# A graph layer over edge tiles of 128: the row loads of targets and types joined, and the split table staged from other addresses with its stores counted in two parts

## The diff under test

A row of 256 targets, or types, comes in one DMA whose rows overlap in the source, where two DMAs of 128 elements a row brought it; the first tile has 6 loads and not 8, the later ones 3 and not 5. The staging area of the split `x` begins at column XS0 = 924 of `agg` and not at 0, so that its first three pieces lie in the region of even pairs and the fourth and the remainder in the other. The stores count on two semaphores: ScalarE's first evacuation waits for three of them, its evacuation of chunk 32 for the other two and for the root products; GpSimd waits for all five as before. The third `xT` buffer moves to the head of `agg`, and root blocks from number 6 on take turns on two buffers.

```diff
--- before.py
+++ after.py
@@ -103,7 +103,7 @@
         return min(2 * GC, NCH - p * 2 * GC)
 
     def row_loads(t):
-        return 8 + 5 * t if t < NTL - 1 else 8 + 5 * (NTL - 2) + 7
+        return 6 + 3 * t if t < NTL - 1 else 6 + 3 * (NTL - 2) + 7
 
     with ExitStack() as ctx:
         def sb(name, shape, dt):
@@ -171,16 +171,20 @@
         (T_B, T_NEXT, T_B65, T_LAST, T_BG, T_OFF, T_LASTG, T_OFF2, T_RISE) = range(9)
 
         XST = (XT + 1) * 2 * F
-        pieces = agg[:, 0:XST].rearrange("p (t f) -> p t f", f=2 * F)
-        stage = agg[:, 0:XST].bitcast(F32R).rearrange("p (t f) -> p t f", f=2 * F)
-        xnat = agg[:, XST:XST + (XT + 1) * F].rearrange("p (t f) -> p t f", f=F)
-        assert XST + (XT + 1) * F <= 2 * PREG and XST >= PREG
-        rest = agg[:, XST + (XT + 1) * F:2 * PREG]
+        XS0 = PREG - 3 * XPIECE * 2 * F
+        XN0 = XS0 + XST
+        XN1 = XN0 + (XT + 1) * F
+        assert XS0 >= 512 and XN0 >= PREG and XN1 + 512 <= 2 * PREG
+        pieces = agg[:, XS0:XN0].rearrange("p (t f) -> p t f", f=2 * F)
+        stage = agg[:, XS0:XN0].bitcast(F32R).rearrange("p (t f) -> p t f", f=2 * F)
+        xnat = agg[:, XN0:XN1].rearrange("p (t f) -> p t f", f=F)
+        rest = agg[:, XN1:2 * PREG]
+        head = agg[:, 0:XS0]
 
         WLO = R - RING
         first_x = wsb[:, WLO * F:R * F].rearrange("p (c f) -> p c f", f=F)
 
-        xTs = [xT, rest[:, 0:512], rest[:, 512:1024]]
+        xTs = [xT, rest[:, 0:512], head[:, 0:512]]
 
         xin = agg[:, PREG:PREG + NT * P].rearrange("p (t f) -> p t f", f=F)
         oo = [agg[:, PREG + (NT + s * BG) * P:PREG + (NT + (s + 1) * BG) * P].rearrange("p (t f) -> p t f", f=F)
@@ -235,6 +239,7 @@
         hi_rdy = sem("hi_rdy")
         lo_rdy = sem("lo_rdy")
         tab_out = sem("tab_out")
+        tab_rest = sem("tab_rest")
         srcf_rdy = sem("srcf_rdy")
         src_ps = sem("src_ps")
         src_rdy = sem("src_rdy")
@@ -305,6 +310,9 @@
 
         block = ctx.enter_context(nc.Block())
 
+        def root_x(b):
+            return xTs[b % NXT if b < UP else b % 2]
+
         def root_bank(b):
             return (ps[b % NXT], ps[NXT + b % NXT]) if b < UP else (tb[0], tb[1])
 
@@ -361,17 +369,19 @@
                 def rows(vec, lo, hi):
                     return vec[lo:hi].rearrange("(c e) -> c e", e=P)
 
+                def spans(vec, lo, m):
+                    return bass.AP(tensor=vec.tensor, offset=vec.offset + lo, ap=[[P, m], [1, HW]])
+
                 if t == 0:
                     sp.dma_start(dend[:], dst[E - 1:E].rearrange("(a e) -> a e", a=1).to_broadcast([P, 1])).then_inc(rows_in, 16)
                 if t < NTL - 1:
                     sp.dma_start(srcr[:], rows(src, a, a + n)).then_inc(rows_in, 16)
                     for tile, vec in ((dsth, dst), (eth, et)):
                         if t == 0:
-                            sp.dma_start(tile[0:1, HALO:P], vec[0:HALO].rearrange("(a e) -> a e", a=1)).then_inc(rows_in, 16)
-                            sp.dma_start(tile[1:TC, 0:P], rows(vec, HALO, n - HALO)).then_inc(rows_in, 16)
+                            sp.dma_start(tile[0:1, HALO:HW], vec[0:HW - HALO].rearrange("(a e) -> a e", a=1)).then_inc(rows_in, 16)
+                            sp.dma_start(tile[1:TC, :], spans(vec, P - HALO, TC - 1)).then_inc(rows_in, 16)
                         else:
-                            sp.dma_start(tile[:, 0:P], rows(vec, a - HALO, a - HALO + n)).then_inc(rows_in, 16)
-                        sp.dma_start(tile[:, P:HW], rows(vec, a + HALO, a + HALO + n)).then_inc(rows_in, 16)
+                            sp.dma_start(tile[:], spans(vec, a - HALO, TC)).then_inc(rows_in, 16)
                     return
 
                 m = NR - 1
@@ -379,8 +389,8 @@
                 sp.dma_start(srcr[0:m, :], rows(src, a, b)).then_inc(rows_in, 16)
                 sp.dma_start(srcr[m:m + 1, 0:ELAST], src[b:E].rearrange("(a e) -> a e", a=1)).then_inc(rows_in, 16)
                 for tile, vec in ((dsth, dst), (eth, et)):
-                    sp.dma_start(tile[0:NR, 0:P], rows(vec, a - HALO, E)).then_inc(rows_in, 16)
-                    sp.dma_start(tile[0:m, P:HW], rows(vec, a + HALO, E)).then_inc(rows_in, 16)
+                    sp.dma_start(tile[0:m, :], spans(vec, a - HALO, m)).then_inc(rows_in, 16)
+                    sp.dma_start(tile[m:NR, 0:P], rows(vec, b - HALO, E)).then_inc(rows_in, 16)
                 sp.dma_start(dsth[m:m + 1, P:HW], dpad[0:1, :]).then_inc(rows_in, 16)
 
             sp.wait_ge(cleared, 3)
@@ -401,9 +411,9 @@
                 if q < 4:
                     lo, hi = q * XPIECE, (q + 1) * XPIECE
                     sp.dma_start(xtab[0:XT * P, :].rearrange("(p t) f -> p t f", t=XT)[:, lo:hi, :],
-                                 pieces[:, lo:hi, :]).then_inc(tab_out, 16)
+                                 pieces[:, lo:hi, :]).then_inc(tab_out if q < 3 else tab_rest, 16)
                 else:
-                    sp.dma_start(xtab[XT * P:N, :], pieces[0:NREM, XT, :]).then_inc(tab_out, 16)
+                    sp.dma_start(xtab[XT * P:N, :], pieces[0:NREM, XT, :]).then_inc(tab_rest, 16)
             sp.dma_start(wsb[:, 0:WLO * F].rearrange("p (r f) -> p r f", f=F),
                          w_rel[0:WLO].rearrange("r p f -> p r f")).then_inc(w_in, 16)
 
@@ -492,13 +502,15 @@
             nc.gpsimd.iota(iota3[:], [[IW, 3], [1, IW + 1]], base=0, channel_multiplier=0,
                            allow_small_or_imprecise_dtypes=True).then_inc(consts, 1)
             nc.gpsimd.memset(rest, 0.0).then_inc(consts, 1)
+            nc.gpsimd.memset(head, 0.0).then_inc(consts, 1)
 
             pool.wait_ge(src_rdy, 1)
             for c in range(RING):
                 pool.indirect_dma_start(
                     out=first_x[:, c, :], out_offset=None, in_=x,
                     in_offset=bass.IndirectOffsetOnAxis(ap=srcT[0][:, c:c + 1], axis=0)).then_inc(gath[c], 16)
-            pool.wait_ge(tab_out, 16 * 5)
+            pool.wait_ge(tab_out, 16 * 3)
+            pool.wait_ge(tab_rest, 16 * 2)
             for c in range(RING, NCH):
                 t, k = c // TC, c % TC
                 if k == 0:
@@ -589,7 +601,7 @@
                 if b > UP:
                     pe.wait_ge(root_h, b - UP)
                 pe.wait_ge(root_xT, b + 1)
-                nc.tensor.matmul(root_bank(b)[1][:, 0:n * P], wsum[:], xTs[b % NXT][:, 0:n * P], start=True,
+                nc.tensor.matmul(root_bank(b)[1][:, 0:n * P], wsum[:], root_x(b)[:, 0:n * P], start=True,
                                  stop=True).then_inc(root_ps, 1)
 
             def aggregate(c):
@@ -748,9 +760,11 @@
             def root_copy(b):
                 n = 4 if b < NROOT - 1 else 1
                 act.wait_ge(root_tr, b + 1)
-                if b >= NXT:
+                if NXT <= b < UP:
                     act.wait_ge(root_ps, b - NXT + 1)
-                nc.scalar.activation(xTs[b % NXT][:, 0:n * P], root_bank(b)[0][:, 0:n * P], ACT.Copy).then_inc(root_xT, 1)
+                if b >= UP:
+                    act.wait_ge(root_ps, b - 1)
+                nc.scalar.activation(root_x(b)[:, 0:n * P], root_bank(b)[0][:, 0:n * P], ACT.Copy).then_inc(root_xT, 1)
 
             def root_up(b):
                 act.wait_ge(root_ps, b + 1)
@@ -769,7 +783,7 @@
             act.wait_ge(cleared, 3)
             for q in range(5):
                 split(q)
-            act.wait_ge(consts, 10)
+            act.wait_ge(consts, 11)
             root_copy(0)
             root_copy(1)
             first_rows(0)
@@ -788,7 +802,7 @@
             root_up(5)
             for c in range(4, HI_AHEAD):
                 first_rows(c)
-            act.wait_ge(tab_out, 16 * 5)
+            act.wait_ge(tab_out, 16 * 3)
             offs = ()
             for c in range(NCH):
                 t, k = c // TC, c % TC
@@ -798,6 +812,8 @@
                     offs = registers(offrow[t % 2][0:1, k:k + 4], ENG.Activation, WIN - 1)
                 if c == 2 * GC:
                     act.wait_ge(root_tr, NROOT)
+                    act.wait_ge(root_ps, NROOT)
+                    act.wait_ge(tab_rest, 16 * 2)
                 evacuate(c, offs[c % 4])
                 if c + HI_AHEAD < RING:
                     first_rows(c + HI_AHEAD)
```

## The program it belongs to

```python
seg  = dst * R + edge_type                       # R = 65
sums = segment_sum(x[src], seg, N * R)           # N = 6250
agg  = (sums / maximum(cnt, 1.0)).reshape(N, R, 128)
h = einsum('nri,rio->no', agg, W_rel) + x @ W_root + bias + x @ W_res + b_res
h = relu((h - mean(h, 0)) * rsqrt(var(h, 0) + EPS) * gamma + beta)
out = layernorm(x + h)
```

## Where the time went without the edit

| | |
|---|---|
| time, median of 3 (lowest, highest) | 2438.36 us (2437.49, 2438.68) |
| profiled execution: its time, its span | 2439.0 us, 2437.3 us |
| granted TensorE clock, mean | 0.927 |
| busy: PE, PEld, DVE, ACT, POOL | 85%, 79%, 55%, 60%, 61% |
| chain that ended last | PE 71%, ACT 11%, issue 9% |
| share of the 16 DMA engines, queues 0 and 1 | 37.3%, 3.6% |

### Profiler output for the unedited kernel

How to read it: one execution, slowest core, us unless ns; L and a number is a source line. 1 busy time by engine, 2 the same in 40 slices (tenths; PEclk the granted TensorE clock), 3 DMA queues, 4 the chain that set the end, 5 groups by cost and what they waited for, 6 DMA issues and landing times.

```text
span 2437.3 us, 38048 instructions
## 1 busy us (share of the span) xinstructions
PE 2064.7 (85%) x13298; PEld 1935.4 (79%) x13298; DVE 1348.3 (55%) x2530; ACT 1465.4 (60%) x1650; POOL 1496.0 (61%) x1581
## 2 busy tenths in 40 slices
PE   5888888888788878888888889888888888888987
PEld 4788887778777868888888888787887877887887
DVE  6665555555555455556456555555555545545645
ACT  5665566655665665665665665666566656566563
POOL 6666666666666666666666666666666666666640
PEclk8898899999999999998989889899989989999999
DMA  8543433433443333344343343343443333434333
GB/s 273 155 89 87 95 87 88 92 89 87 90 93 88 89 90 89 87 95 89 89 94 88 90 94 90 88 94 87 90 93 90 89 86 90 89 88 90 87 72 107
DMA packets 244737, 233.85 MB, mean 96 GB/s; under 512 B 27097, under 2 KB 239491, under 8 KB 243907
## 3 DMA queue, kind: packets, MB, share of 16 engines
q0 software_dynamic: 223056, 203.79, 37.3%
q1 hardware_dynamic: 21491, 27.60, 3.6%
HBM read 218.48 MB, written 12.80 MB: 95 GB/s over the span
## 4 chain that ended last, share of the span: by engine, by line
PE 71%; ACT 11%; issue 9%; another core or an unknown queue 4%; DVE 2%; ACTq 1%; POOL 1%; DMA 1%; SPq 0%; DVEq 0%; POOLq 0%
PE tb L642 36%; PE ps L612 21%; ACT agg L745 11%; PE ps L618 10%; PE tb L542 3%; DVE onehot L980 1%; POOL wsb L498 1%; ACTq L745 0%; PE tb L592 0%; DMA wsb<-in_x_dram,srcT 0%; DVE lst L1169 0%; DVE same L920 0%; DVE agg L1193 0%; DMA eth<-in_edge_type_dram 0%
## 5 line engine op out<-in xcount | busy, mean ns | idle before, releaser
L507 POOL DMA_INDIRECT xg<-xtab,srcT x1545 | 1469.8, 951 | 850.4 <-issue 362.5
L745 ACT ACTIVATE agg<-ps 128x390 f32 (+1 forms) x1563 | 1422.5, 921 | 912.1 <-PE ps L618 456.2
L980 DVE TENSOR_SCALAR onehot<-iota,segT,vT 128x456 fp32r<-128x456 f32 x1563 | 1086.5, 741 | 788.4 <-PE ps L618 529.8
L642 PE MATMUL tb<-agg,wsb 128*128 128x144 f32 x6370 | 1252.1, 321 | 240.8 <-issue 145.8
L642 PEld LDWEIGHTS tb<-agg,wsb 128*128 128x128 f32 x6370 | 950.2, 204 | 275.6 <-issue 179.0
L612 PE MATMUL ps<-onehot,xg 128*128 128x390 f32 (+1 forms) x3126 | 1031.2, 413 | 46.1 <-issue 42.7
L618 PEld LDWEIGHTS ps<-onehot,xg 128*128 128x128 f32 x2930 | 576.4, 202 | 53.6 <-issue 49.5
L612 PEld LDWEIGHTS ps<-onehot,xg 128*128 128x128 f32 x3126 | 540.2, 204 | 85.2 <-issue 69.6
L618 PE MATMUL ps<-onehot,xg 128*128 128x66 f32 x2930 | 476.8, 242 | 39.4 <-issue 38.7
L542 PE MATMUL tb<-same,identb 128*128 128x512 bf16 x416 | 108.1, 384 | 9.3 <-DVE same L920 9.0
L998 DVE SCALAR_TENSOR_TENSOR tmph<-iota,lastg,tb 128x72 f32<-128x72 f32 x98 | 27.8, 284 | 143.8 <-remote 126.0
(11 more groups left out here) (129 smaller groups left out, 335.5 us busy)
## 6 DMA issues: line engine op xcount, KB each, us to landing
xg<-xtab,srcT POOLq DMA_INDIRECT x1545
xtab<-agg SPq DMA_DIRECT2D x4, 1536.0 KB
hinit<-H SPq DMA_DIRECT2D x1, 3125.0 KB
agg<-in_x_dram SPq DMA_DIRECT2D x4, 768.0 KB, 6.6
out_dram<-agg SPq DMA_DIRECT2D x6, 448.0 KB, 3.0
dsth<-in_dst_dram SPq DMA_DIRECT2D x23, 64.0 KB
eth<-in_edge_type_dram SPq DMA_DIRECT2D x23, 64.0 KB
srcr<-in_src_dram SPq DMA_DIRECT2D x12, 64.0 KB
```

The source lines that it names most:

```text
L507: pool.indirect_dma_start(out=xg[c % RING][:], out_offset=None, in_=xtab.bitcast(F32R), in_offset=bass.IndirectOffsetOnAxis(ap=srcT[t % 2] ...
L642: ins = nc.tensor.matmul(o, wsb[:, r * F:(r + 1) * F], pair_rhs(p, r), start=(r == 0), stop=(r == R - 1))
L745: nc.scalar.activation(agg_group(g)[:, bass.ds(off, n), :], ps[c % NPS][:, 0:n * R].rearrange("f (n r) -> f n r", r=R), ACT.Copy).then_inc ...
L980: nc.vector.tensor_scalar(onehot[o][:].rearrange("p (a b) -> p a b", a=3), iota3[:, :, 0:IW], segT[t % 2][:, k:k + 1], vT[t % 2][:, k:k + ...
```

## A guess before measuring

The first 45 us were taken as bound by the last load of types, VectorE and GpSimd's gathers, and the rest by TensorE. The sum was 2438.4 - 1.2 - 0.5 = 2436.7 us, range 2432.5 to 2439.2.

## Measured

About level: a run takes 0.22% more time than it did.

| | before | changed |
|---|---|---|
| time, median of 18 (lowest, highest) | 2440.96 us (2437.49, 2444.28) | 2445.51 us (2443.16, 2450.48) |
| ratio, 95% interval | | 1.0022 (1.0015 to 1.003) |
| profiled execution: its time, its span | 2439.0 us, 2437.3 us | 2452.65 us, 2450.9 us |
| busy: PE, PEld, DVE, ACT, POOL | 85%, 79%, 55%, 60%, 61% | 85%, 79%, 55%, 60%, 61% |
| chain that ended last | PE 71%, ACT 11%, issue 9% | PE 72%, issue 9%, ACT 9% |

The change makes the kernel slower by 0.22%, about 5 us. The profiled execution of the changed kernel lies 7 us above its own median, so the two spans are not compared as a whole; the start, where the change acts, is.

What follows compares the result with a forecast made beforehand.

Steps and rivals of the forecast that it cites:

- the last load of types is issued earlier and lands after the same 5.98 us as before: In the first 45 us: issue at about 3.4 to 4.6 us, not 5.21, and landing 0.6 to 1.8 us earlier.
- The term of minus 1.2 us: At the start: the gain counted for the last load of types landing 0.6 to 1.8 us earlier.
- the loads of x move up too: At the start: with two issues off SyncE's queue, loads of x, split, stores and gathers move up with the types' load.
- ScalarE's earlier release: At ScalarE's first evacuation: waiting for fewer stores gains 0.5 us, since the gather of chunk 11 must still be copied first.
- the stores are the gate of TensorE's 5.0 us: At the first root product: if stores hold ScalarE, all 5.0 us could go, time near 2432 us; chance one in seven.
- The bound of 1.7 us for the stores: At ScalarE's earlier release: a 1.7 us wait on an unnamed DMA queue is the most the stores can account for.
- time gained or lost at the start is kept: From the first root product on TensorE carries the chain, so a shift at the start reaches the end, once.
- TensorE's clock: Over TensorE's 71% of the chain: mean grant 0.4% below 0.927 would add about 7 us, ending at 2444 us.

## Looking back

### Why the prediction was wrong

**The main cause.** The kernel became slower by 0.22% (about 5 us) because the first tile's joined load of 127 rows, twice over (targets, then types), is worked off by a single DMA engine, row after row, and each row is now 1 KB and takes 43 ns where the 512 B row took 24 ns. The half of each row that other engines had brought, in a DMA of 128 rows, was moved onto that one engine. The rows landed 5.1 us later (first use at 16.40 us against 11.29), and the loop's first matmul started 5.28 us later. Put into the kernel before by themselves, the joined loads took 2446.94 us, ratio 1.0022 (1.0008 to 1.0036), which is the whole loss; with the first tile's loads alone put back the changed kernel took 2442.17 us against 2441.51 us of the kernel before (ratio 0.9995); with the 127 rows cut into 112 and 15 it took 2436.33 us (ratio 0.9981). The Trainium skill has the rule, in "DMA: Bandwidth & Descriptors", section "Why a DMA increments its semaphore by 16 and not by 1": a DMA gets the largest number of engines, up to 16, that divides the size of the outermost dimension (above size 1) on both of its sides, and 127 partitions are named as a case of one engine. The trace agrees, with a packet share of 6.8% of 16 engines, about one sixteenth, over 5 to 9 us.

**The step that failed: the last load of types is issued earlier and lands after the same 5.98 us as before.** The earlier issue was right: 4.41 us, within the 3.4 to 4.6 us forecast. But the 5.98 us from its issue to its landing were not a fixed latency. They were the time of rows queued on one engine, so they grew with the bytes of the 127-row DMA: the same link took 11.90 us. The term of minus 1.2 us should have been plus 5.1 us. The trace of before had the sign: between 6.3 and 8.2 us only one sixteenth of the DMA engines' time was in use, at 21 GB/s, while the load of types issued at 5.21 us had not landed. With the rows cut into 112 and 15 the link took 1.83 us from an issue at 4.28 us.

**The step beside it: the loads of x move up too, since two issues of 1.48 and 2.49 us leave SyncE's queue.** The loads of x were issued 3.0 us earlier, but the first piece came 5.1 us later, at 18.12 us. With the rows cut into 112 and 15 the load of x was issued at nearly the same moment (4.75 against 4.70 us) and the piece was there at 9.27 us. The 2.49 us were no price of an issue but a wait that went with the slow rows: that issue ended at 7.70 us, and the first series of 127 rows, the targets, ended at 7.8 us. In the changed kernel the next issue behind the rows, the first of x, took 4.95 us in its place and ended at 9.65 us, again with the targets (9.7 us); in the kernel before with the joined loads alone it was 5.60 us, to 10.32 us (10.3 us). Until 10.6 us no packet of x was moved on any engine. The piece then came 2.3 us after the last row of types (15.8 us), where before it came 2.2 us after it (10.8 and 13.05 us), which fits a share of the piece that stands behind the rows on the busy engine; that share was not seen by itself, and why the issue waits is not shown.

**The step on the stores: ScalarE's earlier release is worth about 0.5 us, and with one chance in seven the stores are the gate of TensorE's 5.0 us.** No gain was seen: the kernel with the new staging addresses and store counts, and the loads as before, took 2441.07 us, ratio 0.9993 (0.9982 to 1.0004), and its first root product in the loop was not earlier (45.14 against 44.54 us). That the gathers, and not the stores, hold ScalarE was read rightly from the chain; the case of 2432 us by the stores is refuted by that start. The bound of 1.7 us for the stores was taken from a wait that has nothing to do with them. It ends at 68.52 us, 25 us behind the first evacuation, the only one that waits for the stores:

```profile
68.52 0.93 ACT L745 ACTIVATE agg<-ps 128x390 f32 x1 [1.71 <-remote]
```

In the changed kernel the first evacuation did gain 0.5 us on the shift of 5.3 us, whatever its cause, and it was lost at once, since the root copy stands behind the copy of the next gathered chunk.

**The step from the start to the end: time gained or lost at the start is kept.** Right: 5.3 us at the first matmul, 4.6 us between the medians (2445.51 and 2440.96) and 5.4 us by the ratio. The way to the slower side that the prediction named, TensorE's clock, was not the one: the loss was there before TensorE's loop began. Slower had been given a chance of 0.04, and for that other reason.

**The range.** It was built on a median of three runs, 2438.36 us; 18 runs of the same kernel have 2440.96 us and reach from 2437.49 to 2444.28. Even a change without effect would have lain above its upper end of 2439.2 us, so only the changed kernel's further 4.6 us belong to the failed step.

### What to carry to other kernels

Before two DMAs are merged, look at how many rows the outermost dimension has: halving the number of transfers doubles the bytes of each row, and where the rows sit on one DMA engine the time nearly doubles too (24 to 43 ns a row here), for this load and for what is issued behind it. A stretch of the DMA view with one sixteenth of the engines busy and some 20 GB/s is a sign of it; here 112 and 15 rows for 127 took the first use of the data from 16.40 to 6.22 us and the kernel from 2445.51 to 2436.33 us. The kernel before had its 127 rows on one engine too, which is why the cut kernel is also faster than that one, by 5.2 us. Whether the joining itself gives anything once the rows are spread was not tested. A link of the chain called DMA is not a fixed latency until its packets have been looked at, and neither is the length of an issue in SyncE's queue: it can hold a wait.

### What the runs showed of the hardware

- One DMA engine took a 1 KB row every 43 ns (24 GB/s) and a 512 B row every 24 ns (21 GB/s): on one engine the time goes nearly by the bytes, not by the number of rows. A 1 KB packet's own time is 46 ns; each begins a little before the last has ended.
- A DMA spread over many engines and queued behind a load of 127 rows lands late too: the first piece of x took 13.4 us from issue (4.70 to 18.12 us) where it took 4.5 us (4.75 to 9.27 us) behind the cut loads. For the first 5.9 us of that no packet of it was moved, though 15 of the 16 engines were free.
- An issue of a DMA behind two loads of 127 rows ended with the first of the two loads, in three kernels: at 7.70 us (rows to 7.8 us), 9.65 us (9.7 us) and 10.32 us (10.3 us). With 112 and 15 rows the last load of types took 0.42 us to issue.
- Against the changed kernel, the cut loads moved the first use of the rows by 10.2 us (16.40 to 6.22 us), the first piece of x by 8.9 us (18.12 to 9.27 us), the loop's first matmul by 9.2 us (41.18 to 31.96 us) and the medians by 9.2 us (2445.51 and 2436.33 us, taken in different comparisons, each with an interval of 2 to 3 us to either side): within that noise this start carries through one to one.
